# Moving interaction products batch by batch, and the last two blocks' layers in earlier rounds

### What does this kernel compute?

```python
e = jnp.stack([tbl_0[ids[:, 0]], ..., tbl_31[ids[:, 31]]], axis=1)   # 512 x 32 x 256
z = einsum('bnd,bmd->bnm', e, e)[:, iu, ju]                          # 512 x 496, pairs i < j
h = concatenate([z, dense_ctx], axis=1)                              # 512 x 512
h = maximum(h @ W_top1 + b_top1, 0.0)                                # 512 x 512
h = maximum(h @ W_top2 + b_top2, 0.0)                                # 512 x 256
y = h @ W_top3                                                       # 512 x 1
```

### Which lines change?

Products are moved one batch at a time, in that batch's own round, behind its `dots` and ahead of the copies of `xt`; each of the two product banks holds one batch, and VectorE and ScalarE take two quads each. The layers of block 1 go one round sooner, block 2's first layer goes wholly into round 12, its second into 13, its third into 14. Flipped layers 0 and 1 go into rounds 13 and 14, 2 ahead of the last two fills; turns follow one step behind. VectorE's code for block 2's second layer goes to ScalarE.

```diff
@@ -29,7 +29,6 @@
 LAST_FILLS = [2] * (GATHERS[1] // 2 - 1) + [1, 1]
 BLOCK = 128
 BATCHES = BLOCK // SAMPLES
-UNIT = 2
 JJ = N_FIELDS // QUADS
 KEEP = 7
 ROWS = 28
@@ -41,7 +40,8 @@
 WARM_UP = 9
 FIRST_IDS = 4
-LAST_QUADS = range(2), range(2, QUADS)
+DVE_QUADS, ACT_QUADS = range(2), range(2, QUADS)
 COPIED_BY_ACT = 0, 3
@@ -61,17 +61,19 @@
 FILLS_IN = [2, 2, 1, 2, 3, 3, 4, 3, 3, 3, 3, 2, 2, 3, 4]
 ROUNDS = len(FILLS_IN)
-LEAD_LAYER1 = {5: (0, [0]), 6: (0, [3]), 7: (0, [6]), 9: (1, [0]), 10: (1, [3]), 11: (1, [6]), 13: (2, [0, 1]),
-               14: (2, [4, 5])}
-TRAIL_LAYER1 = {5: (0, [1, 2]), 6: (0, [4, 5]), 7: (0, [7]), 9: (1, [1, 2]), 10: (1, [4, 5]), 11: (1, [7]),
-                13: (2, [2, 3]), 14: (2, [6, 7])}
-RELU1_IN = {7: 0, 11: 1, 14: 2}
-LAYER2_IN = {8: 0, 12: 1}
-LAYER3_IN = {9: 0, 13: 1}
+LEAD_LAYER1 = {5: (0, [0]), 6: (0, [3]), 7: (0, [6]), 8: (1, [0]), 9: (1, [3]), 10: (1, [6]), 12: (2, range(4))}
+TRAIL_LAYER1 = {5: (0, [1, 2]), 6: (0, [4, 5]), 7: (0, [7]), 8: (1, [1, 2]), 9: (1, [4, 5]), 10: (1, [7]),
+                12: (2, range(4, 8))}
+RELU1_IN = {7: 0, 10: 1, 12: 2}
+LAYER2_IN = {8: 0, 11: 1, 13: 2}
+LAYER3_IN = {9: 0, 12: 1, 14: 2}
+FLIP_IN = {13: 0, 14: 1}
+TURN_IN = {14: 0}
 FOUND_BANKS = [(2, 3), (0, 1)] * 3 + [(0, 1)] * 2
 PRODUCTS_FREE = 5
-MOVES_IN = {2: 0, 4: 1, 6: 2, 8: 3, 10: 4, 12: 5, 14: 6}
 def build_tower(nc, table, first_ids, ids, small_tables, small_ids, dense, w1, w2, b2, w3, out):
@@ -130,7 +132,7 @@
         xt_ps = [ctx.enter_context(nc.psum_tensor(f"xt_ps{n}", [P, 512], F32)) for n in range(3)]
         banks = [ctx.enter_context(nc.psum_tensor(f"bank{n}", [P, 512], F32)) for n in range(5)]
-        dots_ps = [bank[:].rearrange("p (u g j) -> p u g j", u=UNIT, g=GROUPS) for bank in banks[2:4]]
+        dots_ps = [bank[:, 0:GROUPS * Q].rearrange("p (g j) -> p g j", g=GROUPS) for bank in banks[2:4]]
         l1_ps = [[bank[:, n * BLOCK:(n + 1) * BLOCK] for n in range(N1)] for bank in (banks[4], banks[0])]
         l2_ps = [banks[1][:, n * BLOCK:(n + 1) * BLOCK] for n in range(N2)]
         l3_ps = banks[1][0:1, N2 * BLOCK:(N2 + 1) * BLOCK]
@@ -245,34 +247,21 @@
         def fills_in(r):
             return range(EARLY + sum(FILLS_IN[:r]), EARLY + sum(FILLS_IN[:r + 1]))
-        def dots_place(n):
-            return (n // UNIT % 2, n % UNIT) if n < NM - 1 else (0, 0)
-        def moves(v, s, batches=range(UNIT)):
-            b, at = v // UNIT, v % UNIT * UNIT
-            first, number = batches[0], len(batches)
-            bank, u = dots_place(v * UNIT + first)
+        def moves(n, s):
+            b, at = divmod(n * SAMPLES, BLOCK)
             for q in range(QUADS):
                 skip = int(q == 0)
-                to = pairs[Q * q:Q * (q + 1), b % 2, skip:, (at + first) * SAMPLES:(at + first + number) * SAMPLES]
-                source = dots_ps[bank][Q * s:Q * (s + 1), u:u + number, :, q * JJ + skip:(q + 1) * JJ]
-                to = to.rearrange("i j (u m) -> i j u m", m=SAMPLES)[:, :, :, s * GROUPS:(s + 1) * GROUPS]
-                yield to, source.rearrange("i u g j -> i j u g")
+                to = pairs[Q * q:Q * (q + 1), b % 2, skip:, at + s * GROUPS:at + (s + 1) * GROUPS]
+                column = q * JJ
+                source = dots_ps[n % 2][Q * s:Q * (s + 1), :, column + skip:column + JJ]
+                yield to, source.rearrange("i g j -> i j g")
         def turned_parts(m):
             return (h1[:, (NB - 1) % 2, :, m * SAMPLES:(m + 1) * SAMPLES],
                     turn_ps[m].rearrange("p (k m) -> p k m", k=N1))
-        def dve_quads(v):
-            return range(3)
-        def act_quads(v):
-            return range(len(dve_quads(v)), QUADS)
         block = ctx.enter_context(nc.Block())
@@ -374,13 +363,13 @@
                         dve.wait_ge(dots_done, n - KEEP + 1)
                     nc.vector.tensor_copy(*kept_parts(n)).then_inc(kept_dve, 1)
-            def move(v, quads, batches=range(UNIT)):
-                dve.wait_ge(dots_done, v * UNIT + batches[-1] + 1)
-                if v % UNIT == 0 and v // UNIT >= 2:
-                    dve.wait_ge(l1_done, N1 * (v // UNIT - 1))
-                for s in quads:
-                    for to, source in moves(v, s, batches):
+            def move(n):
+                dve.wait_ge(dots_done, n + 1)
+                if n % BATCHES == 0 and n // BATCHES >= 2:
+                    dve.wait_ge(l1_done, N1 * (n // BATCHES - 1))
+                for s in DVE_QUADS:
+                    for to, source in moves(n, s):
                         done = nc.vector.tensor_copy(to, source)
                 done.then_inc(moved_dve, 1)
@@ -397,27 +386,21 @@
                     nc.vector.tensor_tensor(row_ids[:, FIRST_IDS:], gather_ids[:, 0, :], gather_ids[:, 1, :],
                                             ALU.add).then_inc(ids_ready, 1)
             for r in range(ROUNDS):
-                if r in MOVES_IN:
-                    move(MOVES_IN[r], dve_quads(MOVES_IN[r]))
                 for two in twos_in(r + 1):
                     prepare(two)
                 for n in KEPT_IN.get(r, ()):
                     take_kept(n)
+                if r in FLIP_IN and FLIP_IN[r] not in COPIED_BY_ACT:
+                    copy_flipped(FLIP_IN[r])
+                move(r)
                 for f in fills_in(r):
                     if f == NF - 2:
-                        move(NM // UNIT - 1, LAST_QUADS[0], range(1))
-                        dve.wait_ge(biases_in, 32)
-                        dve.wait_ge(l2_done, (NB - 1) * N2)
-                        for k in range(N2):
-                            nc.vector.tensor_scalar(h2[:, k, :], l2_ps[k], b2_sb[:, k:k + 1], 0.0,
-                                                    ALU.add, ALU.max).then_inc(h2_ready, 1)
-                        copy_flipped(1)
+                        copy_flipped(2)
                     take_xt(f)
-            move(NM // UNIT - 1, LAST_QUADS[0], range(1, UNIT))
-            copy_flipped(2)
+            move(NM - 1)
             dve.wait_ge(turned, 3)
             nc.vector.tensor_scalar(*turned_parts(2), 0.0, None, ALU.max).then_inc(last_h1_dve, 1)
+            dve.wait_ge(biases_in, 32)
             dve.wait_ge(l2_done, NB * N2)
             nc.vector.tensor_scalar(h2[:, N2 - 1, :], last_l2_ps[N2 - 1], b2_sb[:, N2 - 1:N2], 0.0,
                                     ALU.add, ALU.max).then_inc(h2_ready, 1)
@@ -455,13 +438,13 @@
                         act.wait_ge(dots_done, n - KEEP + 1)
                     nc.scalar.copy(*kept_parts(n)).then_inc(kept_act, 1)
-            def move(v, quads, batches=range(UNIT)):
-                act.wait_ge(dots_done, v * UNIT + batches[-1] + 1)
-                if v % UNIT == 0 and v // UNIT >= 2:
-                    act.wait_ge(l1_done, N1 * (v // UNIT - 1))
-                for s in quads:
-                    for to, source in moves(v, s, batches):
+            def move(n):
+                act.wait_ge(dots_done, n + 1)
+                if n % BATCHES == 0 and n // BATCHES >= 2:
+                    act.wait_ge(l1_done, N1 * (n // BATCHES - 1))
+                for s in ACT_QUADS:
+                    for to, source in moves(n, s):
                         done = nc.scalar.copy(to, source)
                 done.then_inc(moved_act, 1)
@@ -500,10 +483,10 @@
                     take_xt(f)
             act.wait_ge(biases_in, 32)
             for r in range(ROUNDS):
-                if r in MOVES_IN:
-                    move(MOVES_IN[r], act_quads(MOVES_IN[r]))
                 for n in KEPT_IN.get(r, ()):
                     take_kept(n)
+                if r in TURN_IN:
+                    relu_turned(TURN_IN[r])
                 if r in LAYER2_IN:
                     relu2(LAYER2_IN[r], l2_ps, range(N2))
                 if r in LAYER3_IN:
@@ -511,20 +494,18 @@
                 if r in RELU1_IN:
                     b = RELU1_IN[r]
                     relu1(b, banks[4 if b % 2 == 0 else 0][:].rearrange("p (k m) -> p k m", k=N1))
+                if r in FLIP_IN and FLIP_IN[r] in COPIED_BY_ACT:
+                    copy_flipped(FLIP_IN[r])
                 for two in twos_in(r):
                     prepare(two + AHEAD)
                     keep_found(two)
+                move(r)
                 for f in fills_in(r):
                     if f == NF - 2:
-                        move(NM // UNIT - 1, LAST_QUADS[1], range(1))
-                        copy_flipped(0)
-                        relu_turned(0)
+                        relu_turned(1)
                     take_xt(f)
-            move(NM // UNIT - 1, LAST_QUADS[1], range(1, UNIT))
+            move(NM - 1)
             copy_flipped(3)
-            keep_y(NB - 2, l3_ps)
-            relu_turned(1)
             relu_turned(3)
             relu2(NB - 1, last_l2_ps, range(N2 - 1))
             keep_y(NB - 1, last_l3_ps)
@@ -571,7 +552,6 @@
             def dots(half):
                 n, h = divmod(half, 2)
```

(33 more changed lines are left out.)

### Where does the old version spend its time?

How to read it: one execution, slowest core, us unless ns; L and a number is a source line. 1 busy time by engine, 2 the same in 40 slices (tenths; PEclk the granted TensorE clock), 3 DMA queues, 4 the chain that set the end, 5 groups by cost and what they waited for, 6 DMA issues and landing times.

```text
span 245.2 us, 6854 instructions
## 1 busy us (share of the span) xinstructions
PE 182.9 (75%) x3062; PEld 152.8 (62%) x3062; DVE 83.3 (34%) x227; ACT 72.5 (30%) x161; POOL 102.7 (42%) x110
## 2 busy tenths in 40 slices
PE   7999643248988466787496959658485869999985
PEld 6888521125877254666294849448365769999874
DVE  2993020203758203534611060305210422615431
ACT  3570240023956701311310031206030303514322
POOL 2787777735775626212617060744463410000000
PEclk9999795557999959777768597958778879999999
DMA  6997353424886934312703120231322110000000
GB/s 176 337 363 236 109 166 112 119 74 130 256 248 188 289 139 151 99 57 85 234 28 89 42 67 21 86 88 47 88 64 67 43 47 4 6 3 5 3 5 0
DMA packets 12726, 26.80 MB, mean 109 GB/s; under 512 B 2901, under 2 KB 3609, under 8 KB 12698
## 3 DMA queue, kind: packets, MB, share of 16 engines
q0 software_dynamic: 4992, 13.64, 18.7%
q1 hardware_dynamic: 7562, 12.47, 16.1%
q10 hardware_dynamic: 144, 0.26, 0.5%
HBM read 26.36 MB, written 0.00 MB: 108 GB/s over the span
## 4 chain that ended last, share of the span: by engine, by line
PE 72%; issue 24%; DMA 2%; ACT 1%; DVE 1%; SPq 0%
PE bank L548 24%; PE bank L597 16%; PE bank L604 13%; PE xt_ps L567 12%; PE bank L631 2%; PE bank L657 2%; DMA small_sb<-small_tables 2%; PE xt_ps L657 1%; PE bank L665 1%; DVE pairs L384 1%; ACT xt L448 0%; ACT h L481 0%; DVE xt L367 0%; ACT high L435 0%; PE xt_ps L665 0%
## 5 line engine op out<-in xcount | busy, mean ns | idle before, releaser
L336 POOL DMA_INDIRECT rows<-table,row_ids x104 | 102.0, 981 | 93.9 <-PE xt_ps L567 55.9
L597 PE MATMUL bank<-xt 128*32 128x32 f32 x2048 | 41.8, 212 | 35.6 <-issue 34.7
L597 PEld LDWEIGHTS bank<-xt 128*32 128x32 f32 x2048 | 31.4, 122 | 45.5 <-issue 42.6
L448 ACT COPY xt<-xt_ps 128x512 f32<-128x512 f32 (+1 forms) x43 | 22.4, 555 | 107.5 <-PE xt_ps L567 80.4
L548 PE MATMUL bank<-one_hot,low 128*128 128x512 f32 (+1 forms) x128 | 33.0, 376 | 10.9 <-issue 10.6
L548 PE MATMUL bank<-one_hot,high 128*128 128x512 f32 (+1 forms) x128 | 35.7, 399 | 7.2 <-issue 7.1
L367 DVE COPY xt<-xt_ps 128x512 f32<-128x512 f32 (+1 forms) x14 | 9.1, 653 | 92.1 <-PE xt_ps L567 92.1
L356 DVE TENSOR_SCALAR one_hot<-small_ids_sb,first_sb 128x512 fp32r<-128x512 int32 (+1 forms) x64 | 24.7, 422 | 36.0 <-remote 22.2
L548 PEld LDWEIGHTS bank<-one_hot,low 128*128 128x128 f32 x128 | 24.0, 221 | 18.0 <-issue 15.3
L567 PE MATMUL xt_ps<-ident,rows 128*128 128x128 f32 x208 | 32.8, 308 | 2.8 <-issue 2.1
L604 PE MATMUL bank<-pairs,w_sb 128*128 128x128 f32 x192 | 32.6, 328 | 1.0 <-issue 1.0
(11 more groups left out here) (34 smaller groups left out, 45.0 us busy)
## 6 DMA issues: line engine op xcount, KB each, us to landing
small_sb<-small_tables SPq DMA_DIRECT2D x32, 256.0 KB
w_sb<-w SPq DMA_DIRECT2D x8, 256.0 KB
rows<-table,row_ids POOLq DMA_INDIRECT x104
small_ids_sb<-small_ids SPq DMA_DIRECT2D x3, 256.0 KB
small_ids_sb<-small_ids SPq DMA_DIRECT2D x4, 128.0 KB
w_sb<-w SPq DMA_DIRECT2D x1, 512.0 KB
small_ids_sb<-small_ids ACTq DMA_DIRECT2D x1, 256.0 KB
ids_sb<-ids SPq DMA_DIRECT2D x1, 100.0 KB, 3.8
```

Of the source, the lines that this page charges most:

```text
L336: nc.gpsimd.indirect_dma_start(rows[:, i % ROWS, :], None, table, bass.IndirectOffsetOnAxis(ap=row_ids[:, i:i + 1], axis=0)).then_inc(gath ...
L448: nc.scalar.copy(*fill_parts(f)).then_inc(xt_act, 1)
L597: done = nc.tensor.matmul(dots_ps[bank][Q * s:Q * (s + 1), u, g, :], x, x, start=(c == 0), stop=(c == DC - 1))
```

### What were the times without the change?

| | |
|---|---|
| time, median of 3 | 247.08 us (246.56 to 248.08) |
| profiled execution, its time | 247.08 us |
| its span | 245.2 us |
| TensorE busy, share of the span | 182.9 us, 75% |
| VectorE busy | 83.3 us, 34% (227 instructions) |
| ScalarE busy | 72.5 us, 30% (161 instructions) |
| GpSimd busy | 102.7 us, 42% |
| mean granted TensorE clock | 0.84 |
| chain that ended last | TensorE 72%, issue 24% |

### Did it help?

The edit cost 4.2% of the run time.

The changed kernel takes 257.31 us (median of 10 runs, 256.20 to 261.89) beside 247.58 us for the kernel before (10 runs, 245.05 to 248.95). The ratio is 1.0423, 95% interval 1.0373 to 1.0472; the medians lie 9.7 us apart. The profiled executions have spans of 256.5 and 245.2 us. ScalarE's busy time rose from 72.5 to 87.9 us and its instructions from 161 to 247, as it now moves half of the products in smaller pieces; TensorE's (185.0 us) and VectorE's (83.5) hardly moved.

What follows compares the result with a forecast made beforehand. From 200 us on TensorE was taken to bound the kernel, busy 20.00 of 20.00 us; +1.9, +1.0, +0.7, -1.2 and -1.0 summed to +1.4 us, giving 248.5 us, range 244.0 to 251.5.

Steps and rivals of the forecast that it cites:

- Uncovered moves, +1.9: End of the kernel: batch 14's flipped layer stands ahead of the last batch, so the last moves leave TensorE idle, +1.9 us.
- A wait of 1.0 for `xt` copies ahead of batch 14's products: Round 13: TensorE has little but three fills while ScalarE and VectorE do moves and copies; estimated wait 1.0 us.
- 0.7 for the flip's moves: The flipped layer of batch 14 waits for its moves after two fills of 1.02 us, +0.7 us.
- -1.2 behind the last products: Block 2's third layer, two turned layers and their activations go, and the last flipped layer starts unhindered, -1.2 us.
- -1.0 from block 1's first layer falling into TensorE's gaps: 24 products, about 3 us, move from the full stretch into one with gaps not shown to be free; counted -1.0 us.
- the last flipped layer starts unhindered: Behind the last products: part of the -1.2 us term, claiming that nothing holds up the start of the last flipped layer.

### Why was the prediction wrong?

The forecast was 248.5 us, 1.4 us slower, with a range up to 251.5 us; the kernel took 257.3 us beside 247.6, 4.2% slower. The sign of the sum was right, its size was not.

The main cause of the loss is the flipped layer of batch 14 standing ahead of the last batch's products instead of behind them. With that one move made in the kernel before, and nothing else, the ratio is 1.026 (1.012 to 1.041). The end of the kernel, all that follows the fills behind batch 11's products, is then 3.6 us longer. The flip takes 1.95 us ahead of the last products; where it used to run, TensorE waits 1.90 us for those products to be moved; and the next flip runs at a granted clock of 0.55 to 0.60 for 3.61 us instead of about 1.9. With that one flip put back in the changed kernel, the ratio falls from 1.042 to 1.016 (257.5 us beside 253.3) and the end is 4.3 to 4.7 us shorter, over half of the 8.2 us that the change loses there.

- *Uncovered moves, +1.9.* Right: the flip takes 1.95 us ahead of the last products, and in its old place stands a wait of 1.64 for the moves.
- *A wait of 1.0 for `xt` copies ahead of batch 14's products, 0.7 for the flip's moves.* Near: 0.79 and 0.77 us.
- *-1.2 behind the last products.* Smaller: from the end of the last moves to the end of the last copy it took 7.23 us before (236.40 to 243.63) and 8.16 after (246.82 to 254.98), of which 1.65 is the slow flip, so -0.7.
- *-1.0 from block 1's first layer falling into TensorE's gaps.* Not seen. Beside the kernel before with that one flip moved, which up to there is the kernel before, the changed one reached the fills behind batch 11 1.65 us later, and it had done 1.9 us more work by then; but two profiles of the changed kernel differ by 3.7 us at that point, so a gain of 1.0 is neither shown nor excluded. One thing works against it: as the stretch begins in which TensorE has work without a break, the changed kernel runs 5.5 us at a granted clock of 0.50, the other 3.3 us at 0.57.
- *The step that failed: "the last flipped layer starts unhindered", and with it a sum of waits alone.* TensorE's work was taken as fixed, so that an idle stretch costs only its own length. It did not: the last flip took 1.65 us more at the low clock. Nor did the sum have a term for gaps that wait for nothing in the trace, of 2.12 and 0.52 us, at the same places of the instruction stream in two profiles; 0.35 us of waiting for block 2's first layer came with them. These 4.6 us are in no term of the forecast. The waits that were forecast came out within 0.3 us.

The rest. Of the terms above, 1.95 + 0.79 + 0.77 - 0.7 + 4.64 make 7.5 of the 8.2 us; small pieces of work that went ahead, such as the third layer of block 2 (0.60 us), are left. The moves alone, in their new form with the old places of all layers, cost 0.8% (0.1 to 1.6%) and nothing at the end of the kernel (35.5 us against 35.7). That moves stand ahead of the `xt` copies is not to blame: with the copies first it was 5.9% slower than the kernel before. With the flips and turns back in their old places, but the layers in their new rounds, 2.0% stayed, and a gap of 2.17 us sat inside the products of batch 13.

Shifting TensorE's instructions by 64 records, with the flip still ahead, took the gap of 2.12 us out of the end and gave the last flip its 1.95 us back: the end was 3.6 to 4.1 us shorter, though the whole was not faster. So the gap belongs to a place in the instruction stream, and that part of the loss can come or go with an edit ahead of it. It cannot be added to what the flip is worth, as the low clock of the last flip goes with either. Why TensorE waits at that place stays open; that it waits for its next instructions is argued, from one packet of instructions that landed just ahead of the gap.

### What carries over to other kernels?

Before work is moved sooner on a full engine, ask what it hides where it is. The last piece that depends on nothing new belongs beside the last copies that everything waits for; moved ahead of them, it costs its own length there and leaves an idle stretch where it was. Price an idle stretch of TensorE near the end with the clock in it: 1.90 us of waiting made the next 1.95 us of work 3.61, though after 1.64 us in another run it stayed at 1.95. And where a trace shows gaps with no releaser, count the instructions between them; equal distances speak for the place in the stream, and here 64 added records moved the gaps elsewhere.

### What did the runs show of the hardware that was not expected?

Gaps of 2.00 to 2.43 us with no releaser stood at the end of a run of 128 tiny products (1.27 us in all), ahead of the same product in four profiles with the same instructions up to there, and went when 64 records were added ahead. Their size is not fixed: a place 253 matmul records earlier had gaps of 0.52, 0.85 and 0.97 us in three of these profiles and none in the fourth. Waits for the same moves left the clock different: after 1.64 us of waiting alone, behind products without a gap, it stayed at 1.00 and the flip took 1.95 us; after 1.90 us, or after a gap of 2.12 and a wait of 1.64, it fell to between 0.55 and 0.60 and the flip took 3.61 and 3.60. No rule is drawn from these three.
